# A fused convolution and mixture-of-experts kernel: odd groups' kernels copied by two queues, layer ahead of rows, package loads and sums moved

### Which function is being tuned?

```
def _layer(x, style, w, b, mw, mb, typ):
    s = style @ mw.T + mb
    weight = SCALE * w * s[:, None, :, None]
    demod = lax.rsqrt(jnp.sum(weight * weight, axis=(2, 3)) + EPS)
    weight = weight * demod[:, :, None, None]
...
def _L0_ffn_ref(hidden_states, gate_w, bias, Wg, Wu, Wd, Sg, Su, Sd):
    x = hidden_states.reshape(-1, orig_shape[-1])
    scores = jax.nn.sigmoid(x @ gate_w.T) + bias
    topk_w, topk_idx = jax.lax.top_k(scores, TOPK)
    topk_w = topk_w / (jnp.sum(topk_w, axis=-1, keepdims=True) + 1e-20)
...
    z = jax.nn.silu(g) * u
    zw = z * cw.T[:, :, None]
    out = jnp.einsum('eti,ehi->th', zw, Wd)
    out = out + jax.nn.silu(x @ Sg.T) * (x @ Su.T) @ Sd.T
...
x = x + _L0_ffn_ref(_L0_cond_ref(x, cond_512, ...), ...)
x = x + _L1_ffn_ref(_L1_cond_ref(x, cond_512, ...), ...)
```

### What was edited?

The odd group's kernel is copied by two queues: pair 0 by ScalarE, pair 1 by SyncE, from turn 1 on; in the last turn the even kernel is divided between them as well. ScalarE and VectorE take the layer (a1) before the rows (x) of the next even group. In the last turn, transposes, gates and ranks of earlier groups stand before the applies. GpSimd starts the load of package 0 once three groups of rows are in, and that of package 1 in turn 2, and reads rows for scattering earlier. SyncE writes the taps of the second convolution in turn 2 rather than ahead of the turns. The last shared tile's output moves behind the first conversions of the routed tiles, and in the second stage one sum of a group moves to a later turn.

```diff
@@ -365,7 +365,7 @@
         CREDIT = 2
         EARLY_SUMS = 9
         ENDS = {1: 2, 3: 3, 5: 4}
-        SUMS = {0: (9, 10), 1: (11, 12), 2: (13, 14), 3: (15,)}
+        SUMS = {0: (9,), 1: (10, 11), 2: (12, 13), 3: (14, 15)}
 
         PARTS = ((0, 0), (0, 1), (1, 0))
 
@@ -385,7 +385,7 @@
         def taps_of(c, g, part):
             return compact(c, g)[:, PART2 + part:PART2 + K0 * PART2:2]
 
-        def place_kernel(eng, c, g):
+        def place_kernel(eng, c, g, pairs=(0, 1)):
 
             u = g % 2
             if g > 1:
@@ -393,7 +393,7 @@
             else:
                 eng.wait_ge(s_blank, 1 + c)
             hold(eng, s_a0, NG * c + g + 1)
-            for pair in range(2):
+            for pair in pairs:
                 for b in range(2):
                     src = compact(c, g)[(2 * pair + b) * C:(2 * pair + b + 1) * C, :]
                     for q in range(2):
@@ -448,15 +448,18 @@
             for u in range(2):
                 place_kernel(sp, 0, u)
             load_x(2)
-            sp.wait_ge(s_fw[1], 1)
-            sp.dma_start(fw1d, fw[1][:, :, :].rearrange("p k n -> p (k n)")).then_inc(s_fw_out, 16)
             for i in range(NB):
                 for u in range(2):
                     if 2 * i + 3 + u < NG:
                         load_x(2 * i + 3 + u)
+                    if i == 2 and u == 1:
+                        sp.wait_ge(s_fw[1], 1)
+                        sp.dma_start(fw1d, fw[1][:, :, :].rearrange("p k n -> p (k n)")).then_inc(s_fw_out, 16)
+                    if i > 0 and u == 0:
+                        place_kernel(sp, 0, 2 * i + 1, (1,))
                     keep_crow(2 * i + u)
                     if i + 1 < NB and u == 0:
-                        place_kernel(sp, 0, 2 * i + 2)
+                        place_kernel(sp, 0, 2 * i + 2, (0, 1) if i + 2 < NB else (0,))
 
             def load(h, u, src, row, free=True):
 
@@ -949,19 +952,26 @@
                 if n + 1 < NB:
                     a3_high(act, n + 1)
                 if 0 < i < NB:
-                    place_kernel(act, 0, 2 * i + 1)
+                    place_kernel(act, 0, 2 * i + 1, (0,))
                 if n < NB:
+                    a1_high(act, n)
                     x_high(act, 0, 2 * i + 2)
-                    a1_high(act, n)
+                else:
+                    for u in range(2):
+                        xt_high_of(act, 0, 2 * i - 2 + u)
                 conv_rows(act, 0, 2 * i)
-                if i > 0:
+                if 0 < i < NB - 1:
                     for u in range(2):
                         xt_high_of(act, 0, 2 * i - 2 + u)
                 if n < NB:
                     a0_high(act, 0, 2 * n)
+                    if n == NB - 1:
+                        place_kernel(act, 0, 2 * n, (1,))
                     x_high(act, 0, 2 * i + 3)
+                else:
+                    gate_tanh(i - 1)
                 conv_rows(act, 0, 2 * i + 1)
-                if i > 0:
+                if 0 < i < NB - 1:
                     gate_tanh(i - 1)
                 if n < NB:
                     a0_high(act, 0, 2 * n + 1)
@@ -1032,13 +1042,13 @@
                     save(h, 0, ytok, 2 * h)
                     if h + 1 < n:
                         x_tile_of(h + 1, 0)
-                save(n - 1, 1, ytok, 2 * n - 1)
 
             def tiles(h0, n, dst):
 
                 xt_high(h0, 0)
                 xt_high(h0, 1)
                 silu(h0, 0)
+                save(h0 - 1, 1, ytok, NG - 1)
                 with act.Fori(0, n - 1) as i:
                     h = h0 + i
                     xt_high(h + 1, 0)
@@ -1188,6 +1198,10 @@
                     back2(pe, n)
                 if i == 0:
                     bias_sums(pe, 1, 0)
+                if n == NB:
+                    pe.wait_ge(s_logit, i - 1)
+                    for u in range(2):
+                        turn_rows(pe, 0, 2 * i - 2 + u)
                 apply(pe, 0, 2 * i)
                 if i == 0:
                     bias_sums(pe, 1, 1)
@@ -1197,23 +1211,26 @@
                     if i > 2:
                         pe.wait_ge(s_ranked, i - 2)
                     back1(pe, n)
-                if i > 1:
+                if 1 < i < NB - 1:
                     pe.wait_ge(s_logit, i - 1)
-                if i > 0:
+                if 0 < i < NB - 1:
                     for u in range(2):
                         turn_rows(pe, 0, 2 * i - 2 + u)
                 if i == 0:
                     pe.wait_ge(s_dvar, 2)
                 if n < NB:
                     back0(pe, 2 * n)
+                else:
+                    gate(i - 1)
+                    ranks(i - 2, 3, (224, 480))
                 apply(pe, 0, 2 * i + 1)
                 if i == 0:
                     bias_sums(pe, 1, 2)
-                if i > 0:
+                if 0 < i < NB - 1:
                     gate(i - 1)
                 if n < NB:
                     back0(pe, 2 * n + 1)
-                if i > 1:
+                if 1 < i < NB - 1:
                     ranks(i - 2, 3, (224, 480))
             pe.wait_ge(s_logit, NB - 1)
             for u in range(2):
@@ -1621,8 +1638,8 @@
                 if i == 0:
                     bias_evict(dve, link, 1, 0)
                 if n < NB:
+                    a1_low(dve, n)
                     x_low(dve, 0, 2 * i + 2)
-                    a1_low(dve, n)
                 if i == 0:
                     bias_evict(dve, link, 1, 1)
                 if i > 0:
@@ -1781,7 +1798,6 @@
                         gated(h + 1, 0)
                     for part in between.get(h, ()):
                         part()
-                rows_and_x(n - 1, 1)
 
             def tiles(h0, n, amid):
                 def pair(h, part=None):
@@ -1796,6 +1812,7 @@
 
                 xt_low(h0, 0)
                 xt_low(h0, 1)
+                rows_and_x(h0 - 1, 1)
                 gated(h0, 0)
                 with dve.Fori(0, n - 1 - len(amid)) as i:
                     pair(h0 + i)
@@ -2017,13 +2034,12 @@
                     split_piece(m, piece(n, 2), n == 1)
                 pool.wait_ge(s_pk, 2 * m + 2)
 
+            pool.wait_ge(s_x0, 96)
             load_pack(0)
-            load_pack(1)
             pool.wait_ge(s_edges, 1)
             pool.wait_ge(s_bias_step, 8)
             pool.wait_ge(s_rsum, 2)
             pool.wait_ge(s_squared, 2)
-            pool.wait_ge(s_fw_out, 16)
             pool.wait_ge(s_k3[1], 1)
             pool.wait_ge(s_bt[1], 3)
 
@@ -2036,13 +2052,15 @@
                 if n == PIECES - 1:
                     pool.wait_ge(s_pk, 2 * m + 2)
 
-            def scatters(i):
+            def scatter_rows(i):
                 for u in range(2):
                     g = 2 * i + u
                     if i:
                         hold(pool, s_scat[u], 16 * TOP0 * i)
                     hold(pool, s_saved[u], 64 * i + 64)
                     pool.dma_start(prow[:, u, :], xtok[g * P:(g + 1) * P, :]).then_inc(s_pool_in[u], 16)
+
+            def scatters(i):
                 hold(pool, s_slots, i + 2)
                 for u in range(2):
                     g = 2 * i + u
@@ -2058,10 +2076,15 @@
                     if 2 * i + u < EARLY_PACKS * PIECES:
                         pool.wait_ge(s_xl[0], 2 * i + 3 + u)
                         early_piece(2 * i + u)
+                if i == 2:
+                    load_pack(1)
                 if i > 1:
+                    scatter_rows(i - 2)
                     scatters(i - 2)
             for i in (NB - 3, NB - 2):
+                scatter_rows(i)
                 scatters(i)
+            scatter_rows(NB - 1)
             pool.wait_ge(s_conv[0], NG)
             load_pack(2)
             load_pack(4)
@@ -2073,6 +2096,7 @@
                 pool.indirect_dma_start(out=xs, out_offset=bass.IndirectOffsetOnAxis(ap=padi[:, e:e + 1], axis=0),
                                         in_=zero[:, :], in_offset=None).then_inc(s_padded, 16)
             pool.wait_ge(s_route, 1)
+            pool.wait_ge(s_fw_out, 16)
             for m in range(EARLY_PACKS, 4):
                 split_pack(m)
                 load_pack((2, 5, 3, 6)[m])
```

### What did one profiled run look like?

One profiled execution on the slowest core, in us unless ns is written; L12 is line 12 of the kernel. 1 busy time (PEld: TensorE's weight loads), 2 busy tenths in 40 slices (PEclk: granted clock), 3 DMA queues, 4 the chain that ended last, 5 costly groups with the idle time before them and its releaser, 6 DMA issues.

```text
span 993.6 us, 17408 instructions
## 1 busy us (share of the span) xinstructions
PE 889.6 (90%) x4998; PEld 764.7 (77%) x4999; DVE 458.7 (46%) x1348; ACT 351.4 (35%) x923; POOL 474.5 (48%) x456
## 2 busy tenths in 40 slices
PE   4978899789897999999969999999968776999997
PEld 4878899788675777777757777777768675889996
DVE  6725444434552333332312323233357844766665
ACT  2434644332221334343313333333334230324331
POOL 3414334456388772269699940000156652552431
PEclk9989998879998999999979999999999875979998
DMA  7296798968997674647667533433369687795651
GB/s 171 65 258 174 210 287 258 265 222 285 319 331 209 178 224 124 170 135 229 177 176 222 165 106 106 106 106 106 117 190 297 197 248 210 210 256 149 174 151 64
DMA packets 117441, 189.86 MB, mean 191 GB/s; under 512 B 19728, under 2 KB 59664, under 8 KB 117008
## 3 DMA queue, kind: packets, MB, share of 16 engines
q1 hardware_dynamic: 67264, 79.76, 30.4%
q0 software_dynamic: 24288, 75.81, 25.8%
q10 hardware_dynamic: 25840, 33.70, 9.7%
HBM read 108.66 MB, written 59.57 MB: 169 GB/s over the span
## 4 chain that ended last, share of the span: by engine, by line
PE 70%; DVE 11%; DMA 6%; POOL 4%; issue 3%; ACT 2%; ACTq 2%; SPq 2%; POOLq 0%; DVEq 0%
PE bank L719 52%; PE bank L729 5%; PE bank L1239 4%; DVE csum L1837 3%; PE bank L837 3%; PE bank L737 2%; DMA x_tile<-in_x 2%; PE bank L1257 2%; ACTq L401 2%; SPq L401 1%; DMA gath<-tile_y,yslot 1%; POOL pack L2002 1%; PE bank L738 1%; POOL gath L2110 1%; POOL composite L401 1%
## 5 line engine op out<-in xcount | busy, mean ns | idle before, releaser
L719 PE MATMUL bank<-pack,xT 128*128 (+1 forms) x1332 | 368.1, 417 | 15.2 <-POOL pack L2002 8.6
L719 PEld LDWEIGHTS bank<-pack,xT 128*128 128x128 f32 x1332 | 244.1, 195 | 62.1 <-issue 15.0
L719 PE MATMUL bank<-pack,zT 128*128 (+1 forms) x570 | 149.7, 398 | 6.8 <-DVE zT L1745 6.7
L1740 DVE TENSOR_TENSOR xT<-bank,xT 128x512 fp32r<-128x512 f32 x95 | 65.5, 691 | 188.9 <-ACT xT L979 188.8
L719 PE MATMUL bank<-xin,composite 128*128 128x256 f32 x960 | 132.5, 300 | 11.2 <-DMA composite<-kernels 8.7
L719 PEld LDWEIGHTS bank<-xin,composite 128*128 128x128 f32 x960 | 128.4, 211 | 13.7 <-DMA composite<-kernels 10.4
L729 PE MATMUL bank<-A,back_taps 128*128 128x224 f32 (+2 forms) x720 | 110.2, 310 | 29.3 <-DVE A L668 21.2
L719 PEld LDWEIGHTS bank<-pack,zT 128*128 128x128 f32 x570 | 104.0, 188 | 37.7 <-issue 10.3
L729 PEld LDWEIGHTS bank<-A,back_taps 128*128 128x128 f32 x720 | 102.3, 203 | 33.0 <-DVE A L668 23.4
L2051 POOL DMA_INDIRECT sorted_x<-prow,slot x64 | 63.3, 988 | 76.1 <-DVE slot L1578 42.6
L2002 POOL TENSOR_TENSOR pack<-rawp,pack 128x1552 fp32r<-128x1552 f32 (+1 forms) x28 | 92.1, 3288 | 3.2
(11 more groups left out here) (297 smaller groups left out, 1146.8 us busy)
## 6 DMA issues: line engine op xcount, KB each, us to landing
tin<-sorted_x SPq DMA_DIRECT2D x79, 256.0 KB, 3.1
tile_y<-ty ACTq DMA_DIRECT2D x79, 256.0 KB, 3.6
rawp<-in_packs POOLq DMA_DIRECT2D x53, 256.0 KB, 5.5
rawp<-in_packs POOLq DMA_DIRECT2D x12, 528.0 KB, 7.6
composite<-kernels SPq DMA_DIRECT2D x72, 80.0 KB, 2.3
raw<-in_packs POOLq DMA_DIRECT2D x20, 256.0 KB, 6.2
composite<-kernels ACTq DMA_DIRECT2D x56, 80.0 KB
xrow<-in_x SPq DMA_DIRECT2D x16, 256.0 KB
```

The lines of the kernel that those rows point to most:

```text
L719: mm = pe.matmul(dst, lhs(p), rhs(q), start=start and k == 0, stop=stop and k == n - 1)
L1740: tt(xT[:, u, 1, :, :].rearrange("p c t -> p (c t)"), bank[6 + u][:, :], xT[:, u, 0, :, :].rearrange("p c t -> p (c t)").bitcast(F), SUB). ...
```

### How fast was the old version?

| | us |
|---|---|
| median of 3 runs | 985.79 |
| range | 984.18 to 986.06 |
| the profiled execution, device time | 995.48 |
| its span | 993.6 |

### What did the forecast say?

The prediction took a ring of dependencies, not TensorE's work alone, to set a first-stage turn. Its sum, 27 - 6.5 - 2.9 - 3 - 3, about 12 us added, gave 997 us, range 982 to 1012.

### Faster or slower?

The kernel now needs 1.9% more time.

The changed kernel takes 1003.77 us (median of 4 runs, 1001.15 to 1009.31) against 985.92 us before (median of 4, 984.18 to 986.92). The ratio is 1.019 with a 95% interval of 1.0145 to 1.0235, so it is slower by about 18 us. Its profiled execution took 1003.75 us with a span of 1001.9; that of before was about 10 us above its own median, so differences of the two spans understate the loss by about that much.

The account below looks back on a forecast made before the run.

Parts of the forecast that it names:

- the added wait: First stage, turns 1 to 6: TensorE waits for odd copies held behind the x load; 27 us added, an estimate.
- The chain from the end of the even apply to the odd apply: First-stage turn: layer high 3.0, layer and row low 1.5, x issues 1.3, four copies 2.9, landing 2.2; 10.9 us against 4.6.
- That 2.2 us: End of the first-stage chain: time until the four odd copies land after their issue, 2.2 us.
- 6.3 us a turn: First stage: odd apply's delay, 10.9 us against 4.6 after the even apply's end; 4.5 of it counted.
- fewer package bytes beside the early x loads: First stage: early x loads, landing in 7.1 us, share with fewer package bytes; gain of about 3 us.
- the sums and the boundary to the routed tiles: Later sums and boundary to the routed tiles: perhaps 3 us gained together, an estimate.
- The pause of 6.5 us in turn 0: First stage, turn 0: the layer no longer sits behind x, so the stall of 6.5 us goes.
- The last turn: End of the first stage: last even kernel, issued by two queues, saves half of 5.73 us, 2.9 us.

### Why was the prediction right in its direction, and right in its time only by two misses that cancel?

**Main cause, right.** The prediction said that the four copies given to SyncE's queue would stand behind an x load that waits for the row's low part, and that TensorE would meet that wait ahead of each odd apply. This is the cause of the loss. With only these copies put ahead of the load, the kernel took 970.7 us, 0.9879 of the kernel before beside it (0.9816 to 0.9942), where the change as made is 1.019 of before (1.0145 to 1.0235): about 3% of the time hangs on the order of two items in one queue. With the odd copies all back on ScalarE it took 975.2 us (0.9924). TensorE's waits for copies in the first stage were 8.7 us before, 46.1 us in the change, 20.0 us with the copies ahead of the load and 15.4 us with them on ScalarE.

**The size of the wait, about right in sum.** The prediction counted 27 us for the added wait in turns 1 to 6, 4.5 a turn. From the start of turn 1's even apply to the start of turn 6's odd apply the trace shows 150.4 us after, 122.8 with the copies ahead of the load and 122.6 with all odd copies on ScalarE. So the place behind the load costs about 28 us there, 4.6 a turn. The parts of that sum fit less well than their total:

- The chain from the end of the even apply to the odd apply was put at 10.9 us and measured 12.5 in turn 4. The layer and the row's low part took 4.4 as forecast, the x issues 1.3 and the copies' issues 3.0. The rest is landing, 3.7 us after the last issue ended instead of 2.2.
- That 2.2 us was read as a landing from a place where TensorE did not wait for copies. The kernel before starts turn 5's even apply 2.2 us after the last copy's issue, but TensorE was at work on back0 until then. Where it did wait for copies, ahead of turn 4's even apply, it started 3.8 us after the last issue had ended (4.4 after it began), as its chain of work shows:

```profile
131.06 4.37 DMA composite<-kernels
...
135.47 3.90 PE bank L719 x30
...
151.83 3.00 PE bank L729 x9
```

- After each wait the odd apply itself is slower: 5.80 us at 168.95 against 3.77 us for the even apply at 152.68. The sum left this out. The six odd applies of turns 1 to 6 took 34.9 us together against 26.0 before, where two of them were already slow (5.29 and 5.37), so this adds 1.5 us a turn.
- Against these, the wait replaces others. The prediction cut 6.3 us a turn to 4.5 because some turns of the kernel before had lost 1 to 2 us to ScalarE's late queue already. In the change the even applies of turns 2 to 6 wait for no copies; with all odd copies on ScalarE four of these five do, for up to 2.6 us. That the cut came out so close is in part luck, since the 6.3 was itself too small.

Measured from the start of its issue, the last copy landed after 2.2 us in turn 1 of the change and 4.0 to 4.6 in turns 2 to 6. In all of these turns the copies follow two x loads of 256 KB on the same queue; from turn 2 on GpSimd's loads and scatters run beside them. On the landing, the Trainium skill, DMA: Bandwidth & Descriptors, section Queues, rings and completion order, says that each DMA engine consumes the descriptors of one ring in order. The 4.0 to 4.6 us would agree with copies held behind the loads, but the 2.2 us of turn 1 does not ask for it, and the 4.4 us of before came with no x load issued in the 7 us ahead of that copy. No run here took the loads' bytes away alone, so the cause of the longer landing stays open.

**The rest of the first stage, missed.** The same stretch took 108.5 us before (110.7 in another execution of the same code), so 14 us of the 41.9 that it lost, or 12 by that other execution, are not due to the copies' place in the queue. The prediction had no loss there; it counted 3 us of gain for fewer package bytes beside the early x loads. Of the 14, about 8 lie in turn 2: it took 18.9 us before, 27.3 in the change, 26.8 with the copies ahead of the load and 27.5 with them on ScalarE. In the run with the copies ahead of the load GpSimd issues the moved load of package 1 from 91.1 us on (by 53.8 us before), just after an x load at 90.9, and the last odd copy of the turn, issued at 97.2, lands 10.9 us later. No run put that load back alone, so the cause of these 8 us stays open, as does that of the other 6. The gain of 3 us isn't shown either. ScalarE's waits for the x loads of the first stage fell from 18.3 us to 3.2, but with the copies ahead of the load they were 15.5 and with all odd copies on ScalarE 21.5.

**Layer ahead of rows, part of the chain.** The prediction had the layer in the chain, so that the row's low part came 4.4 us after the even apply. With rows ahead of the layer again and the copies still behind the load, the odd apply came 10.0 us after the even one and not 12.5, and the kernel took 991.4 us, 1.0122 of before (1.0052 to 1.0192). The sign and the rough size held in the trace; the intervals of the two times overlap. What the order costs without the divided copies isn't shown: that kernel took 975.2 us, but it has the later sums, which alone took the kernel before to 968.3.

**The later sums, far too small.** The prediction gave the sums and the boundary to the routed tiles 3 us together. Three sums moved one turn later, and nothing else, gave the kernel before 968.3 us, 0.9835 of before (0.9758 to 0.9912), or 13 us by the medians. In the profile before, VectorE waited 11.8 us for the gather of the second sum in turn 0, and TensorE 10.4 us behind it for a conversion that VectorE held in order behind that sum; GpSimd had issued the gather only after eight copies that waited for an apply. With the later sums both waits were gone. The page before shows this as a slice in which the granted clock of TensorE falls to 0.5 and TensorE has 6 tenths of busy time; the prediction never looked at the second stage. The boundary was not tried by itself: from the first shared product to the first routed one it was 88.4 to 91.5 us in the four traces with the change's code there, and 93.3 and 96.7 in the two with that of before.

**The other gains, partly luck.** The pause of 6.5 us in turn 0 fell to 1.4 us, as forecast, but with the code of the first stage unchanged it was 1.6 us in another run, so it was in large part the state of one execution and not the order of the program. Turn 1's even apply started only 2.8 us earlier. The last turn, where the even kernel is divided as well, gave 2.9 us from the start of turn 6's odd apply to the first shared product, the number forecast. But this stretch took 38.8 us and 36.7 in two executions of before's code, and 34.5 to 37.6 with the change's, so that gain isn't shown.

In sum, the time of 997 us was near the measured 1003.8 because about 14 us of loss in the rest of the first stage, which the sum did not have, were largely offset by the later sums, which gave 13 us where it had counted 3 or less. With the copies ahead of the load, the whole change took 970.7 us, no faster than the later sums alone at 968.3.

### What carries over to other kernels?

When work moves to another queue, write down what stands ahead of it there and what that waits for: issue time saved on one engine is worth nothing if the copy is held behind a load whose buffer comes free only after the work that the copy should feed. Put transfers that are ready early ahead of those that wait late, in the order of readiness. The same holds for sums and gathers: three sums moved a turn later were worth 13 us, since the gather of one of them stood behind copies that waited for TensorE. And read a landing time only where an engine waits for that landing: the start of an engine that was busy until then gives no more than an upper bound.

### What did the runs show of the hardware?

I had not expected the slower apply after a wait. Busy time and granted clock in five stretches of one turn of the changed kernel (stretch, its length, busy us and instructions of PE, PEld, DVE, ACT and POOL, then granted clock, DMA share and GB/s):

```profile
152.70:156.40 3.70, 3.70 (x33) 3.70 (x32) 3.29 (x17) 1.52 (x4) 2.28 (x3) 1.00 0.62 188
161.20:168.90 7.70, 0.01 (x1) 0.00 (x0) 1.84 (x5) 2.26 (x8) 3.06 (x4) 0.63 0.87 281
168.95:171.50 2.55, 2.55 (x12) 2.55 (x13) 0.00 (x0) 0.00 (x0) 0.00 (x0) 0.50 0.85 224
171.50:174.70 3.20, 3.20 (x22) 3.20 (x21) 0.00 (x0) 0.00 (x0) 0.00 (x0) 0.70 0.41 106
174.70:180.00 5.30, 5.30 (x45) 5.30 (x44) 2.91 (x14) 3.16 (x10) 0.00 (x0) 1.00 0.39 106
```

After 7.7 us without work TensorE resumes at a granted clock of 0.50, which is the lower of its two levels, 1.2 GHz, and is at 1.00 again, 2.4 GHz, by 174.70. So in this turn the wait costs its own 7.7 us and 2 us more in the apply behind it. The Trainium skill, TensorE: Matmul & The Clock Gate, section Part 1: The HAM clock gate, says that the throttled state is the default and that activity releases the throttle; the trace agrees, with 0.50 just after the wait and 1.00 further on in the work.
